# Attention on one core: turning a pass's softmax shift through DRAM instead of through TensorE

**Profile.** How to read it: one execution, slowest core, us unless ns; L and a number is a source line. 1 busy time by engine, 2 the same in 40 slices (tenths; PEclk the granted TensorE clock), 3 DMA queues, 4 the chain that set the end, 5 groups by cost and what they waited for, 6 DMA issues and landing times.

```text
span 1905.3 us, 29628 instructions
## 1 busy us (share of the span) xinstructions
PE 1738.1 (91%) x9717; PEld 726.1 (38%) x9718; DVE 1304.9 (68%) x1782; ACT 1143.8 (60%) x2299; POOL 112.6 (6%) x324
## 2 busy tenths in 40 slices
PE   3579999999999999999999999998699899998495
PEld 1242222222222222222222322222566577777253
DVE  4458888888888887888888888871466555564453
ACT  2227777777777777777777777778244466563131
POOL 2110000000000000000000000000000000000232
PEclk8569999999999999999999999999699899998698
DMA  3003102102012021021020110003011000000275
GB/s 106 12 16 38 20 5 23 14 12 22 7 20 23 3 24 20 5 24 14 12 22 8 19 22 3 4 1 124 16 36 36 10 1 0 0 0 1 89 230 157
DMA packets 58662, 56.98 MB, mean 30 GB/s; under 512 B 15641, under 2 KB 54889, under 8 KB 56681
## 3 DMA queue, kind: packets, MB, share of 16 engines
q1 hardware_dynamic: 50355, 46.73, 12.8%
q0 software_dynamic: 2432, 6.30, 1.1%
q10 hardware_dynamic: 5760, 2.49, 0.5%
HBM read 31.61 MB, written 6.37 MB: 20 GB/s over the span
## 4 chain that ended last, share of the span: by engine, by line
PE 82%; SPq 6%; issue 5%; DVE 3%; ACT 3%; DMA 0%; POOL 0%; ACTq 0%; POOLq 0%; DVEq 0%
PE ps L654 21%; PE ps L647 20%; PE ps L581 17%; PE ps L782 4%; PE ps L801 4%; SPq L306 4%; PE ps L744 3%; PE ps L721 3%; PE ps L790 2%; ACT probs L1016 1%; PE ps L666 1%; SPq L301 1%; PE ps L894 1%; PE ps L533 1%; PE ps L593 1%
## 5 line engine op out<-in xcount | busy, mean ns | idle before, releaser
L1215 DVE TENSOR_REDUCE step_max<-ps 128x2 f32<-128x1024 f32 (+1 forms) x832 | 963.3, 1200 | 261.7 <-PE ps L581 261.7
L1016 ACT ACTIVATE probs<-ps 128x512 f32<-128x512 f32 x1632 | 843.5, 604 | 297.3 <-PE ps L647 297.2
L581 PE MATMUL ps<-kbufs,qbufs 75*128 75x512 bf16 (+1 forms) x1664 | 495.8, 381 | 53.2 <-DMA kbufs<-k_parts 53.2
L647 PE MATMUL ps<-qbufs,kbufs 78*128 78x512 bf16 x1632 | 501.2, 382 | 7.3 <-ACT probs L1016 5.5
L654 PE MATMUL ps<-probs,v 128*9 128x512 f32 x3264 | 435.1, 595 | 0.0
L647 PEld LDWEIGHTS ps<-qbufs,kbufs 78*128 78x128 bf16 x1632 | 123.8, 96 | 542.9 <-ACT probs L1016 414.4
L581 PEld LDWEIGHTS ps<-kbufs,qbufs 75*128 75x128 bf16 x1664 | 163.1, 99 | 212.3 <-DMA kbufs<-k_parts 46.9
L1343 DVE COPY probs<-ps 128x512 f32<-128x512 f32 (+1 forms) x104 | 69.7, 671 | 92.1 <-PE ps L790 92.1
L801 PE MATMUL ps<-kbufs,probs 128*128 128x128 f32 (+1 forms) x816 | 109.9, 278 | 0.1
L654 PEld LDWEIGHTS ps<-probs,v 128*9 128x9 f32 x3264 | 49.4, 88 | 154.4 <-ACT probs L1016 128.3
L1069 ACT COPY k_parts<-ps 128x512 f32<-128x512 f32 (+1 forms) x104 | 59.1, 569 | 81.6 <-PE ps L782 80.8
(11 more groups left out here) (216 smaller groups left out, 954.7 us busy)
## 6 DMA issues: line engine op xcount, KB each, us to landing
kbufs<-k_parts SPq DMA_DIRECT2D x135, 102.0 KB
kbufs<-in_ctx_dram SPq DMA_DIRECT2D x6, 1024.0 KB, 9.3
v<-L_ffn_routed_gate_w_dram SPq DMA_DIRECT2D x40, 128.0 KB, 2.9
v<-n_L_ffn_routed_up_w_dram SPq DMA_DIRECT2D x40, 128.0 KB, 3.7
v<-L_ffn_routed_down_w_dram POOLq DMA_DIRECT2D x40, 128.0 KB, 4.0
qbufs<-q_parts SPq DMA_DIRECT2D x288, 8.0 KB
kbufs<-in_L_ffn_We_dram SPq DMA_DIRECT2D x62, 64.0 KB, 1.9
xs_sorted<-zeros SPq DMA_DIRECT2D x1, 2560.0 KB, 16.9
```

The lines of the kernel that those rows point to most:

```text
L581: last = pe.matmul(ps[:, 3 + t, 0:w], qbuf[n % 3][0:ROW_SHIFT, t * P:(t + 1) * P], kbuf[h % 3][0:ROW_SHIFT, s * BANK:s * BANK + w], start= ...
L647: pe.matmul(ps[:, place % RING_BANKS, :], kbuf[(n // 2) % 3][0:ROWS, t * P:(t + 1) * P], qbuf[n % 3][0:ROWS, :], start=True, stop=True).th ...
L1016: act.activation(probs[:, u % SLOTS, :], ps[:, place % RING_BANKS, :], ACT.Exp, scale=SCALE)\
L1215: dve.tensor_reduce(step_max[:, n % 2, 2 * pair:2 * pair + 2, s], ps[:, 3 + 2 * pair:5 + 2 * pair, 0:w], AX.X, ALU.max)\
```

**Old kernel.**

| what | value |
|---|---|
| time, median of 3 runs (lowest to highest) | 1907.53 us (1905.79 to 1909.1) |
| the profiled execution: its time, its span | 1906.9 us, 1905.3 us |
| busy: PE, DVE, ACT, POOL | 91%, 68%, 60%, 6% of the span |
| granted clock in the passes (slices 4 to 27) | 9 in tenths or more, 1.00 in single passes |
| one pass, 540.0 to 577.4 us: PE busy, DVE busy, ACT busy | 37.34, 30.31, 27.13 us of 37.40 |
| the turn, L601: count, mean record | 32, 273 ns |
| the copy of it, L997: count, median record | 32, 238 ns |

**Computes.**

```python
q = _split_heads(Q @ Wq + bq)
k = _split_heads(K @ Wk + bk)
v = _split_heads(V @ Wv + bv)
logits = jnp.einsum('bhqd,bhkd->bhqk', q, k) / jnp.sqrt(jnp.float32(DEPTH))
logits = logits + mask * -1000000000.0
attn = jax.nn.softmax(logits, axis=-1)
ctx = jnp.einsum('bhqk,bhkd->bhqd', attn, v)
```

**Modification.** GpSimd writes all three parts as bf16 into `shift_part`; the two copies into fp32 columns are gone, and so are the turn on TensorE, the copy on ScalarE and the place that the turn had in the ring of three PSUM banks. SyncE stores `shift_part` (128 partitions of 12 values) to a DRAM tensor of 12 rows of 128 values, so that each value of two bytes is a run of its own; it waits for the store, and one load brings three rows of 512 values into `qbuf`. Two DRAM tensors alternate. GpSimd may overwrite `shift_part` when the store before has landed.

```diff
+        shifts = [dram(f"shifts{i}", [3 * HT, P], BF16) for i in range(2)]
...
-        shift_part = sb("shift_part", [P, 2, HT], BF16)
+        shift_part = sb("shift_part", [P, 3, HT], BF16)
         shift_rest = sb("shift_rest", [P, HT])
-        shift_cols = sb("shift_cols", [P, 3, HT])
-        shift_rows = sb("shift_rows", [3 * HT, P], BF16)
...
             def load_shift(n):
-                sp.wait_ge(S["exp_done"], place_shift(n) + 1)
-                for part in range(3):
-                    sp.dma_start(qbuf[n % 3][ROW_SHIFT + part:ROW_SHIFT + part + 1, :],
-                                 shift_rows[part * HT:(part + 1) * HT, :]).then_inc(shift_loaded[n % 3], 16)
+                sp.wait_ge(S["split_done"], n + 1)
+                if n >= 2:
+                    sp.wait_ge(shift_loaded[(n - 2) % 3], 16 * fills_of(n - 2, 3))
+                sp.dma_start(shifts[n % 2].rearrange("c p -> p c"), shift_part[:, :, :].rearrange("p a t -> p (a t)"),
+                             allow_slow_non_contiguous=True)\
+                  .then_inc(S["shift_stored"], 16)
+                sp.wait_ge(S["shift_stored"], 16 * (n + 1))
+                sp.dma_start(qbuf[n % 3][ROW_SHIFT:ROWS, :], shifts[n % 2].rearrange("(a t) p -> a (t p)", a=3))\
+                  .then_inc(shift_loaded[n % 3], 16)
...
             def split_shift(n):
                 pool.wait_ge(S["neg_ready"], n + 1)
                 if n:
-                    pool.wait_ge(S["score_ready"], place_shift(n - 1) + 1)
-                hi, mid = shift_part[:, 0, :], shift_part[:, 1, :]
+                    pool.wait_ge(S["shift_stored"], 16 * n)
+                hi, mid, lo = (shift_part[:, a, :] for a in range(3))
                 pool.tensor_copy(hi, neg_max[:, :]).then_inc(S["split_chain"], 1)
                 pool.wait_ge(S["split_chain"], 3 * n + 1)
-                pool.tensor_copy(shift_cols[:, 0, :], hi)
                 pool.tensor_tensor(shift_rest[:, :], neg_max[:, :], hi, ALU.subtract).then_inc(S["split_chain"], 1)
                 pool.wait_ge(S["split_chain"], 3 * n + 2)
                 pool.tensor_copy(mid, shift_rest[:, :]).then_inc(S["split_chain"], 1)
                 pool.wait_ge(S["split_chain"], 3 * n + 3)
-                pool.tensor_copy(shift_cols[:, 1, :], mid)
-                pool.tensor_tensor(shift_cols[:, 2, :], shift_rest[:, :], mid, ALU.subtract).then_inc(S["split_done"], 1)
+                pool.tensor_tensor(lo, shift_rest[:, :], mid, ALU.subtract).then_inc(S["split_done"], 1)
...
-            def turn_shift(n):
-                place = place_shift(n)
-                wait_bank(place)
-                pe.wait_ge(S["split_done"], n + 1)
-                pe.transpose(ps[0:3 * HT, place % RING_BANKS, 0:P], shift_cols[:, :, :].rearrange("p a t -> p (a t)"),
-                             ident[:, :]).then_inc(S["score_ready"], 1)
...
             for n in range(PASSES):
-                pe.wait_ge(shift_loaded[n % 3], 48 * fills_of(n, 3))
+                pe.wait_ge(shift_loaded[n % 3], 16 * fills_of(n, 3))
                 for s in range(STEPS):
                     score_step(n, s)
...
-                    if s == 10 and n + 1 < PASSES:
-                        turn_shift(n + 1)
...
-            def copy_shift(n):
-                place = place_shift(n)
-                if n:
-                    act.wait_ge(shift_loaded[(n - 1) % 3], 48 * fills_of(n - 1, 3))
-                act.wait_ge(S["score_ready"], place + 1)
-                act.copy(shift_rows[:, :], ps[0:3 * HT, place % RING_BANKS, 0:P]).then_inc(S["exp_done"], 1)
```

More of the change, by code:

```diff
@@ L58 @@
 RING_BANKS = 3
-SHIFT0 = 8
 LOADS = 16 * len(PAIRS)
@@ L64, in key_tiles_of @@
     return STEP_TILES if s < STEPS - 1 else LAST_TILES
-def place_value(c):
-    return c + (1 if c >= SHIFT0 else 0)
 def place_pass(n):
-    return STEPS + 1 + KT * n + max(n - 1, 0) + n
+    return STEPS + KT * n + max(n - 1, 0)
 def place_score(n, t):
-    return place_pass(n) + t + (1 if n >= 1 and t >= 4 * STEP_TILES else 0) + (1 if n < PASSES - 1 and t >= 11 * STEP_TILES else 0)
+    return place_pass(n) + t + (1 if n >= 1 and t >= 4 * STEP_TILES else 0)
 def place_sums(n):
@@ L86, in place_sums @@
     return place_pass(n + 1) + 4 * STEP_TILES
[L89 to L92, removed]
 def fills_of(n, buffers):
@@ L234, in build_program @@
         k_read k_rest k_mid q_ready kparts_ready qparts_ready res_ready max_ready max_free neg_ready
-        split_chain split_done weighed score_ready exp_done acc_copied den_ready
+        split_chain split_done shift_stored weighed score_ready exp_done acc_copied den_ready
         attn_ready rl_ready lg_ready e_ready gates_ready gt_ready gt_copied b2_ready h_ready h_done y_ready
@@ L589, in values @@
             def values(c):
-                place = place_value(c)
+                place = c
                 wait_bank(place)
@@ L636, in _ @@
                 values(c + 1)
-                if c + 2 == SHIFT0:
-                    turn_shift(0)
             values(STEPS - 1)
@@ L985, in copy_values @@
             def copy_values(c):
-                place, w = place_value(c), key_tiles_of(c) * P
+                place, w = c, key_tiles_of(c) * P
                 act.wait_ge(S["score_ready"], place + 1)
@@ L1020, in _ @@
                 copy_values(c)
-                if c + 1 == SHIFT0:
-                    copy_shift(0)
             for n in range(PASSES):
@@ L1030, in _ @@
                         copy_sums(n - 1)
-                    if s == 10 and n + 1 < PASSES:
-                        copy_shift(n + 1)
             copy_acc(PASSES - 1)
```

**After the run.** The kernel now needs 19.0% more time.

The changed kernel takes 2271.43 us (median of four runs, 2267.4 to 2274.1) against 1907.78: a ratio of 1.1905, 95% interval 1.1884 to 1.1926. It is slower by 364 us and lies outside the forecast range.

What follows compares the result with a forecast made beforehand. The prediction took TensorE to bound the kernel: 1907.5 us minus 3.1 for the removed turn, with the added store and load hidden, gave 1904.4 us, range 1901 to 2015; slower by over 0.2% had a chance of 0.35.

Steps and rivals of the forecast that it cites:

- TensorE bounds the passes: Within a pass TensorE works 37.34 of 37.40 us, so removed TensorE work counts and removed ScalarE work does not.
- The turn is worth 0.10 us a pass: TensorE's step with the turn lasts 2.92 us, the next without it 2.82; removing it saves 3.1 us over 31 passes.
- About 9.8 us: Between GpSimd's last subtraction and the next pass's first score, including some 0.3 us from two dropped copies, may pass unseen.
- The store lands after 6.7 us: SyncE's store of 1,536 two-byte runs to DRAM: 2.0 us plus 1,408 further runs at 3.35 ns each.
- The load takes 2.0 us: The load behind the store, bringing the shift for the next pass, takes 2.0 us.
- The chain: Store, load and 0.2 us of hand-overs before the next pass's first score: 8.9 us, hidden by 0.9 us.
- The way to the other side: Two-byte DRAM runs cost twice: store 11.4 us, chain 13.6, 3.8 exposed in 31 passes, 118 us, 2022 us; chance a third.

**Why the prediction was wrong.**

The change turns the shift of each pass by storing 128 x 12 values of two bytes transposed to DRAM and loading them as rows. The main cause of the loss is that this store takes about 15 us in each pass, where the prediction had 6.7: its two-byte writes fall next to one another in DRAM. As many of them placed 512 bytes apart take 3.2 us. With the store left out, and a constant loaded in the shift's place, the kernel takes 1904.32 us; with the store it takes 2271.43.

- *TensorE bounds the passes, so removed TensorE work counts.* Right. Without the store a pass lasts 37.28 us, against 37.40 before.
- *The turn is worth 0.10 us a pass, 3.1 us in all.* Nearly right. By the passes it is 0.12 us, 3.7 us in all; the kernel without the store was faster by 0.27% (0.18 to 0.36), some 5 us.
- *About 9.8 us between the end of the split and the next pass's first score can be used unseen.* Right: TensorE was ready 9.7 us after the split.
- *The store lands after 6.7 us.* This step failed. It took runs of two bytes at the price of runs of 512 bytes, 3.35 ns for each, on top of the time of a small load, and so let the number of runs set the time. It took 15.0 us in the pass whose store is issued at 663.99, and SyncE waits for it 15.2 us on average. The number of runs does not set that. A store of a third of the values in the same layout, 512 runs, takes as long as 1,536, 15.2 us. 1,536 runs of two bytes placed 512 bytes apart take 3.2 us. With 64 bytes of its own for each partition they take 8.7 us, and 128 runs of 24 bytes take 1.4. What counts is how many writes fall into the same stretch of memory.
- *The load takes 2.0 us.* In that pass it took 2.9 until the first score, 2.3 in the median of all passes, a small miss. The chain came to 17.9 us in place of 8.9.
- *The way to the other side: a two-byte run costs twice a run of 512 bytes, 3.8 us exposed, 2022 us.* The direction was right, the mechanism and the price were not. 8.2 us were exposed in that pass. A price for each run would have made the third of a store cheap and the spread store dear, and the runs show the opposite. The stated range ended at 2015 us, below the 2022 us of this way, though it was given a third.
- *What the sum left out altogether: TensorE's clock.* After a wait of 8 us TensorE ran at half speed, 1.2 GHz, and was at full speed again some 6 us after it resumed, in eight passes 9 to 12 us. Over the kernel it was busy 100 us longer with less work, beside 266 us of waiting; together they are the difference of 364 us.

The Trainium skill (DMA: Bandwidth & Descriptors, Specifications) says that transfers below 512 B are done as read-modify-write. The stores agree only in part: 24-byte runs landed in 1.4 us, and two-byte runs were slow where they were neighbours. A read-modify-write in which each write to a stretch waits for the one ahead would fit these times; that is argued, not shown, and the size of the stretch stays open.

Making nobody wait for the store did not help as one would think. A load that depended on nothing but was issued behind the store counted as landed 13 us later, though its packets had passed within 3.5 us of its issue, and the kernel took 2141.93 us. The Trainium skill (DMA: Bandwidth & Descriptors, Queues, rings and completion order) says that the write to a semaphore which ends a DMA lands only after all earlier writes of its DMA engine, and this agrees with the 13 us. With the load issued ahead of the store the kernel still took 2020.64 us: ScalarE and VectorE stopped at the start of most passes until the store began to count as landed. That the store causes this is shown, since without it the stops are gone. In the pass read for this, both waited for TensorE alone, whose work had ended 2.4 and 1.5 us before they resumed: the hand-over between the engines came late. Why the store delays it was not found.

**What to carry to other kernels.**

The price of a DMA with tiny runs can't be read from a row with larger runs, nor from its number of runs: ask how many writes land side by side, and keep a transposing store at the element size off a chain with little slack. Such a store also delays what is issued behind it, so a semaphore or a queue order that looks independent may wait for it all the same. And a wait of TensorE can cost more than its length, as the clock behind it is lower: here 100 us on top of 266.

**What the runs showed of the hardware that was not expected.**

- 1,536 packets of two bytes pass the DMA engines within 2 us, and the store counts as landed 12 us later. The profile's DMA share is low while the transfer is still open.
- Moving values two bytes at a time is slow inside SBUF as well: 1,536 of them, straight from SBUF into three rows by twelve DMAs, took 18.4 us, of which the issuing of the twelve took 7.7.
- With the store in flight and nobody waiting for it, ScalarE and VectorE stood still for about 2 to 4 us at the start of most passes, though the TensorE work that they waited for had ended; they resumed about when the store's first semaphore increment came (628.16 and 628.27 against 628.24).
